# One-hot rows of a sparse-coding kernel: made by VectorE with one 16-bit comparison instead of by ScalarE with two activations

## The edit

ScalarE's two activations (one minus the absolute difference, cut at zero) per one-hot are gone. VectorE makes the one-hot in `ce` itself, just before it uses it, by one `is_equal` of the f16 count row against the atom's number, written as f16 into the same ring. With the `oh` entries out, the plans place the other work anew, TensorE's order has three pieces moved, and the sharing of the three PSUM banks follows that order.

```diff
 VECTOR_PLAN = {
-    0.5: [("co", 0)], 3: [("ce", 0, 0)], 10: [("ce", 0, 1)], 24: [("co", 1), ("ce", 1, 0)],
-    30: [("ce", 1, 1), ("gn", 1, 1)], 37.5: [("gn", 0, 1)], 39.5: [("gn", 0, 2)],
+    1.5: [("co", 0)], 5: [("ce", 0, 0)], 11: [("ce", 0, 1)], 24: [("co", 1), ("ce", 1, 0)],
+    30: [("ce", 1, 1), ("gn", 1, 1)], 35.5: [("gn", 0, 1)], 38: [("gn", 0, 2)],
 }
...
-                elif kind == "oh":
-
-                    g, t, j = a
-                    img = i - back
-                    m = (g * T + t - t % 2) * (KMAX - 1) + 2 * (j - 1) + t % 2
...
-                    place = hot[:, m % HOT_RING, :]
-                    act.activation(place, count[:], ACT.Abs, bias=which[:, img % 2, g, j, t:t + 1], scale=-1.0)\
-                        .then_inc(hot_step, 1)
-                    act.wait_ge(hot_step, at(img, 2 * TILES * (KMAX - 1), 2 * m + 1))
-                    act.activation(place, place, ACT.Relu, bias=plus_minus[:, 0:1], scale=-1.0).then_inc(hot_step, 1)
...
                     for j in range(KMAX):
+                        if j > 0:
+
+                            for n in (first, first + 1):
+                                t = n % T
+                                m = first * (KMAX - 1) + 2 * (j - 1) + t % 2
...
+                                dve.tensor_scalar(hot[:, m % HOT_RING, :], count[:], which[:, img % 2, g, j, t:t + 1], None,
+                                                  ALU.is_equal).then_inc(hot_step, 1)
...
                 if own:
                     convolve(i, 0)
-                if b:
-                    correlate(i, 1, 4)
-                if own:
                     convolve(i, 1)
...
                 if b:
+                    correlate(i, 1, 4)
                     correlate(i, 1, 5)
...
                 if p:
                     recon(i, 2, 1, 2)
                     recon(i, 2, 1, 3)
+                    recon(i, 2, 1, 4)
                 if own:
                     correlate(i, 0, 1)
+                    correlate(i, 0, 2)
+                if here[-1]:
+                    bias(i + 1, 1 - par)
                 if p:
-                    recon(i, 2, 1, 4)
                     recon(i, 2, 1, 5)
                     recon(i, 2, 1, 6)
                     recon(i, 2, 1, 7)
```

More of the change, by code:

```diff
@@ L667, in extra @@
                     for j in range(KMAX):
+                        if j > 0:
+                            for n in (first, first + 1):
+                                t = n % T
+                                m = first * (KMAX - 1) + 2 * (j - 1) + t % 2
+                                if not (img == 0 and m < HOT_RING):
+                                    two, step = divmod(m - HOT_RING, 2 * (KMAX - 1))
+                                    dve.wait_ge(ce_step, at(img, TILES * KMAX, 2 * KMAX * two + step + 3))
+                                dve.tensor_scalar(hot[:, m % HOT_RING, :], count[:], which[:, img % 2, g, j, t:t + 1], None,
+                                                  ALU.is_equal).then_inc(hot_step, 1)
                         for n in (first, first + 1):
@@ L679, in extra @@
                                 m = first * (KMAX - 1) + 2 * (j - 1) + t % 2
-                                dve.wait_ge(hot_step, at(img, 2 * TILES * (KMAX - 1), 2 * m + 2))
+                                dve.wait_ge(hot_step, at(img, TILES * (KMAX - 1), m + 1))
                                 dve.wait_ge(ce_step, at(img, TILES * KMAX, first * KMAX + 2 * (j - 1) + t % 2 + 1))
@@ L1087, in period @@
                     recon(i, 2, 0, 1)
+                    recon(i, 2, 0, 2)
+                    recon(i, 2, 0, 3)
                 if own:
@@ L1090, in period @@
                 if p:
-                    recon(i, 2, 0, 2)
-                    recon(i, 2, 0, 3)
+                    turn(i - 2, 1, 0)
                     recon(i, 2, 0, 4)
-                    turn(i - 2, 1, 0)
                     recon(i, 2, 0, 5)
@@ L1119, in period @@
                     recon(i, 2, 1, 7)
-                if own:
-                    correlate(i, 0, 2)
-                if here[-1]:
-                    bias(i + 1, 1 - par)
                 if own:
@@ L1133, in tail @@
                 correlate(i, 1, 6)
+                turn(i - 2, 0, 3)
                 correlate(i, 1, 7)
-                turn(i - 2, 0, 3)
                 recon(i, 2, 0, 0)
```

## The computation

```python
x = x + circular_conv3x3(gn(x), weight)
X = patches(gn(x)).T                     # [1024, B]
D = dictionary / (norm(dictionary, axis=0) + 1e-10)
G = D.T @ D + 1e-5 * eye(512)
h_bar = (D.T @ X).T; h = h_bar
for k in range(1, 6):
    index = argmax(abs(h * ~mask)); mask[index] = True
    # one more row of the Cholesky factor L from G[I, index]
    I = concat(I, index)
    x_stack = solve(L.T, solve(L, h_bar[I]))
    h = h_bar - einsum('bk,bkn->bn', x_stack, G[I])
coeffs = zeros(B, 512).at[bidx, I].set(x_stack)
x = x + unpatch(D @ coeffs.T)
```

## Baseline

| what | value |
|---|---|
| median of 3 runs | 3541.99 us |
| profiled execution, time / span | 3542.37 / 3540.5 us |
| busy TensorE / VectorE / ScalarE / GpSimd | 3021.8 / 2554.9 / 2387.1 / 1893.8 us (85 / 72 / 67 / 53%) |
| stretch 1000 to 2800 us: busy TensorE / VectorE / ScalarE | 1624.41 / 1390.76 / 1305.10 of 1800 us |
| stretch 3200 to 3541 us (the drain): the same | 186.47 / 227.45 / 169.33 of 341 us |
| granted TensorE clock, whole execution | 0.938 |

### One profiled run, no edit

The page is one execution under the profiler, slowest core; times in us unless marked ns, Lnnn a source line. Parts: engine busy times, 40 slices in busy tenths (PEclk is TensorE's granted clock), DMA queues, the critical chain, the costliest instruction groups (busy, mean ns, idle before and its releaser), DMA issues.

```text
span 3540.5 us, 34757 instructions
## 1 busy us (share of the span) xinstructions
PE 3021.8 (85%) x9424; PEld 1282.2 (36%) x9424; DVE 2554.9 (72%) x6469; ACT 2387.1 (67%) x3923; POOL 1893.8 (53%) x1869
## 2 busy tenths in 40 slices
PE   4995989799898989989898998989898998985547
PEld 1442334343333334333333433333343433332213
DVE  1137877878687787868778776878868687887881
ACT  3555776858677685767768676767867676755534
POOL 0016565646656564655646465555656555566661
PEclk9997999999999999999999999999999999997768
DMA  3433444435254443534444353445434443432232
GB/s 116 154 129 99 153 134 139 130 90 188 63 160 129 145 131 82 192 71 162 115 146 139 90 176 79 153 115 164 123 106 158 91 163 93 129 97 67 52 72 48
DMA packets 130515, 428.37 MB, mean 121 GB/s; under 512 B 55696, under 2 KB 55952, under 8 KB 105616
## 3 DMA queue, kind: packets, MB, share of 16 engines
q0 software_dynamic: 91776, 204.20, 23.6%
q1 hardware_dynamic: 38544, 221.96, 17.5%
HBM read 289.70 MB, written 136.31 MB: 120 GB/s over the span
## 4 chain that ended last, share of the span: by engine, by line
PE 46%; DVE 17%; ACT 11%; issue 10%; DMA 7%; POOL 7%; ACTq 0%; POOLq 0%; DVEq 0%
PE gen_ps L963 19%; PE gen_ps L975 16%; DVE u L880 7%; POOL v L489 6%; PE conv_ps L1031 6%; DMA y_rows<-rb 4%; ACT hot L553 4%; PE conv_ps L1038 3%; DMA v<-gram_rows,cell 3%; DVE top L771 3%; DVE h L888 2%; DVE idx L780 2%; ACT score L644 2%; ACT rb L565 1%; ACT junk_sums L369 1%
## 5 line engine op out<-in xcount | busy, mean ns | idle before, releaser
L489 POOL DMA_INDIRECT v<-gram_rows,cell x1280 | 1277.1, 998 | 882.9 <-DVE cell L789 512.9
L963 PE MATMUL gen_ps<-ct,dt 128*128 128x512 f32 x2048 | 960.2, 625 | 79.8 <-ACT rb L565 57.6
L975 PE MATMUL gen_ps<-dn,z 128*128 128x512 f32 x2048 | 915.5, 600 | 71.6 <-ACT h L588 51.3
L1031 PE MATMUL conv_ps<-xh,wc 128*128 128x512 f32 x1536 | 688.3, 596 | 46.2 <-ACT xa L595 45.2
L501 POOL DMA_INDIRECT u<-marked_rows,chosen x504 | 540.3, 1072 | 309.5 <-DVE chosen L785 160.6
L771 DVE MAX8 top<-score 128x8 f32<-128x512 f32 x640 | 420.5, 691 | 297.5 <-ACT score L644 281.7
L963 PEld LDWEIGHTS gen_ps<-ct,dt 128*128 128x128 f32 x2048 | 402.1, 200 | 603.6 <-issue 574.3
L975 PEld LDWEIGHTS gen_ps<-dn,z 128*128 128x128 f32 x2048 | 385.8, 192 | 568.6 <-issue 524.2
L644 ACT ACTIVATE score<-h 128x512 f32<-128x512 f32 x640 | 374.0, 600 | 296.2 <-DVE top L771 163.9
L880 DVE SCALAR_TENSOR_TENSOR u<-u,nl 128x512 f32<-128x512 f32 x748 | 512.1, 747 | 9.0 <-DMA u<-marked_rows,chosen 5.7
L565 ACT ACTIVATE rb<-gen_ps 128x512 f32<-128x512 f32 x256 | 274.4, 1100 | 273.3 <-PE gen_ps L963 186.3
(11 more groups left out here) (104 smaller groups left out, 1840.3 us busy)
## 6 DMA issues: line engine op xcount, KB each, us to landing
xh<-x_paired SPq DMA_DIRECT2D x128, 650.0 KB, 4.0
xa<-x_pairs SPq DMA_DIRECT2D x64, 1024.0 KB, 6.2
y_rows<-xa SPq DMA_DIRECT2D x64, 1024.0 KB, 5.1
y_rows<-rb POOLq DMA_DIRECT2D x64, 1024.0 KB, 8.5
v<-gram_rows,cell POOLq DMA_INDIRECT x1280, 2.4
u<-marked_rows,chosen POOLq DMA_INDIRECT x504, 3.9
dn<-atoms SPq DMA_DIRECT2D x1, 2048.0 KB, 11.5
gram_rows<-u POOLq DMA_DIRECT2D x4, 256.0 KB, 2.4
```

Source lines behind the costliest of these rows:

```text
L489: pool.indirect_dma_start(v[:, g, k - 1, j, t:t + 1], None, cells, bass.IndirectOffsetOnAxis(ap=cell[:, g, k // (KMAX - 1), j, t:t + 1], a ...
L963: last = pe.matmul(to[:], dt_[:, a, d, :], ct[:, a, :], start=(a == 0), stop=(a == NA - 1))
L975: last = pe.matmul(to[:], z[:, t % 2, d // PATCH, d % PATCH, :], dn[:, d, :], start=(d == 0), stop=(d == ND - 1))
L1031: pe.matmul(conv_ps[:, a], wc[:, tap, a * CIN:a * CIN + P], rows[:, a + 1:a + 2 * CP:2, tap:tap + W], start=(tap == 0), stop=False)
```

## Timing with the edit

Run time went down by 1.0%.

The changed kernel takes 3506.35 us, the median of 3 runs (3504.39 to 3508.4), against 3541.99 us: a ratio of 0.9899, 95% interval 0.9885 to 0.9913. It is 35.6 us faster. The direction was forecast, the size was not: 80 us were forecast, to 3462 us.

The account below looks back on a forecast made before the run. TensorE was taken to bound the kernel where the change acts, about nine tenths busy. From 3541.99 us, 88 us of recovered waits came off and 8 us of added VectorE work went on: 3462 us, range 3385 to 3545 us.

Parts of the forecast that it names:

- The direction: Whole kernel: faster than before, chance 0.75; within 0.2% 0.07; slower 0.18.
- 88 us of recovered waits of TensorE: TensorE's waits and VectorE's matching readiness: a third of 263 us at stake comes back, about 88 us.
- 8 us for the comparisons: VectorE: the added comparison work delays searches and costs the kernel 8 us.
- 112 us of waiting for 154 us of work: VectorE: loses its 112.2 us wait on one-hots, gains 512 comparisons, 154 us; about 42 us more work net.
- three waits scaled up: TensorE's waits for ce, xa and h, 90.1, 22.1 and 21.5 us, scaled by 3540.5/1800 to 263 us with VectorE's matching readiness.
- The cost of one comparison: VectorE's one-hot comparison with 16-bit numbers in and out: estimated at 300 ns, 154 us for 512.
- The rival that was named: VectorE's comparison gets no faster form, costs about the 747 ns update, 382 us in all: 3650 us; chance of slower 0.18.
- Its other half: The rival's share on the path: two fifths of VectorE's 270 us of added work net of the lost wait.
- The drain: The end of the kernel, bound by VectorE: taken as even, no gain or loss.
- VectorE's wait for scores: VectorE idles 139.2 us for scores in the steady stretch; a lighter ScalarE should shorten that.

## Review

### Why the forecast had the sign and missed the size

**The main cause of the result.** The kernel gained 35.6 us, as the remainder of two gains and one loss; the comparisons on VectorE took back more than the freed ScalarE gave. With the one-hots off ScalarE and made by nobody, before's plans took 3478.98 us, 63 us under the kernel before. Put on VectorE, the 512 comparisons brought that to 3548.89 us, a loss of 70. The new plans, TensorE order and banks brought it to 3506.35 us, a gain of 43. In sum -63 + 70 - 43 = -36 us. The move by itself does not pay; it pays only with the work placed anew.

**The step that failed.** The prediction set 88 us of recovered waits of TensorE against 8 us for the comparisons, as VectorE work that delays searches. Its argument was that VectorE exchanges 112 us of waiting for 154 us of work and idles enough to absorb the rest. The 8 us failed: the comparisons cost 70 us with the plans of before, and 91 us in the changed kernel, which took 3415.46 us without them, nine and eleven times as much. The average of VectorE's idle time was the wrong thing to set them against. A comparison stands between a coefficient and TensorE's turn of that row of ce, and there TensorE, the bound, was already waiting for VectorE.

**The 88 us came near, in part by luck.** They were a third, which no row supports, of three waits scaled up from the stretch between 1000 and 2800 us. Leaving out the one-hots and placing the work anew gave back 106 us (63 + 43), or 127 if the new placement is counted without the comparisons (63 us, then 3478.98 to 3415.46). But two thirds of the waits named, 90.1 of 133.7 us, were TensorE's wait for ce, which grew to 118.5 us in that stretch. What went entirely were its waits for ScalarE's evictions of correlations and reconstructions, 21.5 and 18.9 us; the prediction had not listed the second.

**That it is the place and not the load was shown for the changed kernel.** With the comparisons left out of only the two pairs of ce rows that TensorE reaches without waiting, half of them, the kernel took 3500.83 us, 5.5 less than with all; leaving out the other half too saved 85 more. Eight comparisons at 0.27 us are 2.1 us of a pair; taking all out cut TensorE's two waits for ce in a period from 9.6 and 3.5 us to 7.5 and 1.4. That is 4.2 us a period, 68 us over 16; the period fell by 5.7 (202.48 to 196.75 us). Most of the other 1.5 us is TensorE's own busy time, 1.1 us a period less (553.80 to 550.39 us in three periods). After the 3.5 us wait its granted clock was 0.57, near the lower of its two levels (1.2 of 2.4 GHz), after the 1.4 us wait 1.00. Over the execution its busy time fell from 3022.3 to 3001.8 us, so about 20 of the 91 us are slower work and not waiting. With the plans of before it is less clear: there 16.2 of the 37.4 us of TensorE's waits that went with the comparisons, in the stretch from 1000 to 2800 us, were on ScalarE's evictions and 21.2 on ce.

**Why the wait for ce did not shrink.** The pair of ce rows ahead of its largest wait lasted 8.02 us before and 8.36 us after: one-hot waits had been swapped for comparisons. The row that TensorE waits for came 7.84 us after the pair's start in place of 6.79, the pair started 1.4 us sooner after the turn before it, and the wait stayed near 10 us. A second wait of 3.5 us a period is new, at the turn of tile 0. There VectorE's plan has the pair later, and TensorE comes earlier, with one correlation moved behind the turn. With three ce buffers and ScalarE's copies of turned rows moved ahead, putting VectorE's place back took this wait away, and so did a later turn, but neither made the kernel faster.

**The cost of one comparison** was estimated at 300 ns from a 427 ns copy and a 547 ns comparison that writes f32; it was 354 ns. Busy time came to 160.4 us against 154, since the records of neighbouring instructions overlap, so this term held. The Trainium skill, "VectorE: DVE Perf Modes", section "What auto-detection actually checks", says that a one-source operation takes the fourfold form between 16-bit tensors of unit step in SBUF, and the twofold one where only the place in SBUF holds. By the 0.96 GHz of the Trainium skill, same page, section "Specifications", the two differ, as an estimate, by 133 ns for 512 elements. The trace agrees with such a step: with the one-hot in f32 the same line took 478 ns, 124 more, and the kernel 3551.16 us.

**The rival that was named,** a comparison as dear as the 747 ns update and 3650 us, fell with its premise: 354 ns. Its other half was nearer the truth than the 8 us. It put two fifths of VectorE's added work, net of the lost wait, on the path; the runs show the 91 us to be about two thirds of what 512 comparisons at 0.27 us last (138 us), with nothing taken off for that wait.

**The drain** was taken as even, and was about so: 31.5 of the 35.6 us lie in the sixteen periods. **VectorE's wait for scores** was to shorten with a lighter ScalarE; it grew from 139.2 to 229.7 us in the stretch, while a wait of 102.6 us on ScalarE's square root in VectorE's order before (gsc) disappeared. ScalarE was not late for lack of time: it was busy for 49% of the span. In its fixed order it stood before evictions whose matmuls TensorE had not finished: for the convolution alone it idled 431.7 us over the execution after, against 181.6 before. No run tested this reason for the late scores by itself; it is argued and not shown.

### What to carry to other kernels

Price work that moves to another engine at the place where it lands: if the bounding engine already waits there, each microsecond counts in full, whatever the receiving engine's share of idle time, and a little more where its granted clock falls behind the wait. Here 16 comparisons a period, 4.3 us, were worth 5.8 us of the period. Leaving out the instruction in some places only is a cheap way to see which of them count; 256 of 512 carried 85 of 91 us. And where engines run fixed orders, look at the order along with the load: with a third ce buffer and ScalarE's copies placed earlier the same comparisons stayed and the kernel took 3454.48 us, 2.5% under the kernel before, while the third buffer with its pair placed earlier gave 3489.57. Whether these two edits would have helped the kernel before as much, with its one-hots on ScalarE, no run shows.

### What had not been expected

Half a change of the order is worse than none. The changed plans under before's TensorE order took 3668.7 us, 162 more than with their own order, with the same instructions on every engine, and 127 more than the kernel before. And in the version with three ce buffers, putting the first pair of rows earlier on VectorE cut TensorE's wait for ce from 52.9 to 21.0 us but lengthened the kernel by 40 us. The scores came later, and behind them the evictions that TensorE waits for (20.2 to 66.3 us in the same stretch); its own busy time grew too, from 3020.7 to 3037.1 us.
